# Banks of PSUM dealt out anew in a fused attention and expert kernel: four for scores and pieces, three single ones for maxima, and maxima of two heads side by side

## What was changed

Scores and pieces get banks 0 to 3. The maxima get banks 4, 5 and 6 as three single banks in turn: each maxima matmul is now an item of its own, with its own reduce over 512 elements; `maxima` gets a further axis for the two key halves, and `split_max` first takes the larger of the two (stored negated, so with `min`), one more VectorE operation for each pair. The order in a unit is one list of items; there are four: plain units, mixed units (with a piece), units before the first score, and the last ones. In mixed units a piece is cut into four parts. The bias matmul moves from bank 3 to 5, and the two results for the ranks share one bank.

```diff
-STEPS = ((0, 0, 1, 0), (0, 1, 1, 1), (1, 0, 0, 0), (1, 1, 0, 1))
-LAST_STEPS = ((0, 0, 1, 0), (0, 1, 0, 0), (1, 0, 1, 1), (1, 1, 0, 1))
+PLAIN = (("max", 0, 0), ("score", 1, 0), ("max", 0, 1), ("score", 1, 1), ("max", 1, 0), ("score", 0, 0), ("max", 1, 1), ("score", 0, 1))
+MIXED = (("max", 0, 0), ("score", 1, 0), ("piece", 0, 0), ("score", 1, 1), ("piece", 0, 1), ("max", 1, 0),
+         ("max", 0, 1), ("piece", 1, 0), ("score", 0, 0), ("piece", 1, 1), ("score", 0, 1), ("max", 1, 1))
+ALONE = (("max", 0, 0), ("max", 1, 0), ("max", 0, 1), ("max", 1, 1))
+LAST = (("score", 1, 0), ("score", 0, 0), ("score", 1, 1), ("score", 0, 1))
...
+def items_of(u):
+    items = MIXED if u in EXPERT_AT else LAST if u >= LAST_S else ALONE if u < 0 else PLAIN
+    return [i for i in items if not (i[0] == "score" and not 0 <= u < U) and not (i[0] == "max" and u >= LAST_S)]
...
-    last = {bank: (bank - 3, None) for bank in range(3)}
+    last = {bank: (bank - 4, None) for bank in range(4)}
...
-            last.update({bank: (newest + bank / 8, "maxima") for bank in (4, 5, 6)})
+            last.update({bank: (newest + bank / 8, "maxima") for bank in (5, 6)})
...
         def x_bank(i):
-            return 3 + 2 * (i % 2) if i <= last_max else 3
+            return 4 + i % 3 if i <= last_max else 4
...
-            def reduce(x, h):
-                i = X_NO["max", x, h]
+            def reduce(x, h, k):
+                i = X_NO["max", x, h, k]
...
-                dve.tensor_reduce(maxima[:, p % 2, qt, h:h + 1], ps[:, x_bank(i):x_bank(i) + 2, :].rearrange("p a k -> p (a k)"), AX.X, ALU.max,
-                                  negate=True).then_inc(x_read, 1)
+                dve.tensor_reduce(maxima[:, p % 2, qt, h, k:k + 1], ps[:, x_bank(i), :], AX.X, ALU.max, negate=True).then_inc(x_read, 1)
...
+                dve.tensor_tensor(larger[:, s], maxima[:, s, :, :, 0], maxima[:, s, :, :, 1], ALU.min).then_inc(m_step, 1)
+                dve.wait_ge(m_step, 2 * p + 1)
...
-                elif i >= 2:
-                    pe.wait_ge(x_read, i - 1)
+                elif i >= 3:
+                    pe.wait_ge(x_read, i - 2)
...
-            def expert_half(job, c, h):
+            def expert_part(job, c, h, part):
                 r = slice(64 * h, 64 * h + 64)
-                if h == 0:
-                    bank = s_room(job, c)
-                else:
-                    bank = BANK_OF[job, c]
+                if (h, part) == (0, 0):
+                    s_room(job, c)
+                if (h, part) == (1, 0):
                     pe.wait_ge(half_done, HALF_NO[job, c] + 1)
...
             for u in UNITS:
-                for n, (mh, k, sh, q) in enumerate(steps_of(u)):
+                for n, (kind, a, b) in enumerate(items_of(u)):
...
+                    if kind == "max":
+                        find_max(u + LX, a, b)
+                    if kind == "score":
+                        score(u, a, b)
+                    if kind == "piece":
+                        expert_part(*EXPERT_AT[u], a, b)
```

More of the change, by code:

```diff
@@ L100, in numbers @@
                     plain(job)
[L101 to L107, removed]
-            else:
[L109 to L112, removed]
+            if kind == "score":
+                plain(("score", u, a, b))
+            if kind == "max":
+                x_no["max", u + LX, a, b] = len(x_no)
+            if kind == "piece" and (a, b) == (0, 0):
+                opened.append(EXPERT_AT[u])
+            if kind == "piece" and (a, b) == (1, 1):
+                filled.append(EXPERT_AT[u])
         if u in EXPERT_AT:
@@ L655, in _ @@
                     gate_exp()
-                for n, (_, _, h, q) in enumerate(steps_of(u)):
+                for n, (kind, h, q) in enumerate(items_of(u)):
                     for job in CHUNK_AT.get((u, n), ()):
                         take_chunk_job(*job)
-                    if 0 <= u < U:
+                    if kind == "score":
                         weights(u, h, q)
@@ L922, in _ @@
                 if 0 <= u + LX < U:
-                    for h in range(2):
-                        reduce(u + LX, h)
+                    for kind, h, k in items_of(u):
+                        if kind == "max":
+                            reduce(u + LX, h, k)
                     if (u + LX) % KT == KT - 1:
@@ L1019, in _ @@
             pe.wait_ge(bv_ready, 1)
-            pe.matmul(ps[:, 3, 0:E], bv_bc[:, :], wo[:, :], start=True, stop=True).then_inc(bo_ps, 1)
+            pe.matmul(ps[:, 5, 0:E], bv_bc[:, :], wo[:, :], start=True, stop=True).then_inc(bo_ps, 1)
             for _ in range(BRIDGE):
@@ L1037, in ranks @@
                 pe.matmul(ps[:, bank, 0:NE * NT], ones[:, :], chosen[:, :, :].rearrange("p e n -> p (e n)"), start=True, stop=True)
-                pe.matmul(ps[:, bank + 1, 0:NE * NT], before[:, :], chosen[:, :, :].rearrange("p e n -> p (e n)"),
+                pe.matmul(ps[:, bank, NE * NT:2 * NE * NT], before[:, :], chosen[:, :, :].rearrange("p e n -> p (e n)"),
                           start=True, stop=True).then_inc(x_filled, 1)
@@ L1074, in find_max @@
                     pe.wait_ge(pads_ready, 4 * NQ + 2 * max(p - NQ + 1, 0))
[L1075 to L1081, removed]
+                bank = x_room(X_NO["max", x, h, k])
+                pe.matmul(ps[:, bank, :], t[r, 0, qt * P:(qt + 1) * P], t[r, 1, k * CH:(k + 1) * CH],
+                          start=True, stop=True).then_inc(x_filled, 1)
             def weigh(v):
@@ L1120, in expert_half @@
                         t, s = c - 2, c % 2
-                        if h == 0:
+                        if (h, part) == (0, 0):
                             pe.wait_ge(dn_in[s], 16 * (t // 2 + 1))
                             pe.wait_ge(hid_ready, t + 1)
[L1124 to L1127, removed]
+                        mm = pe.matmul(ps[:, bank, P:P + E], hid[r, s, part * P:(part + 1) * P], dn_w[r, s, part, :],
+                                       start=(h == 0 and part == 0), stop=(h == 1 and part == 1 and c >= TILES))
+                    if c < TILES and part == 1:
                         if h == 0:
@@ L1133, in expert_half @@
                     s, a = c % 2, ("gate", "up").index(job)
-                    if h == 0:
+                    if (h, part) == (0, 0):
                         pe.wait_ge(gu_in[s], 32 * (c // 2 + 1))
                         pe.wait_ge(s_read, s_taken("rows", c))
[L1137 to L1140, removed]
+                    mm = pe.matmul(ps[:, bank, part * P:(part + 1) * P], gu_w[r, s, a, part * P:(part + 1) * P], xg_T[r, s, :],
+                                   start=(h == 0 and part == 0), stop=(h == 1 and part == 1))
+                if part == 1:
+                    mm.then_inc(half_done if h == 0 else s_filled, 1)
             def turn_attn(b, a):
```

51 lines of the change are left out of this document (16 added, 35 removed).

## The program it belongs to

```
q, k, v  = xn Wq + bq, xn Wk + bk, xn Wv + bv      # 16 heads of 8 channels
attn     = softmax(q k^T / sqrt(8)) v ; out = attn Wo + bo
logits   = xn router_w^T                           # 8 experts, the best 2 per token
g        = sigmoid(top 2) / (their sum + 1e-10)
out     += sum over the 2: g * (silu(xn w_gate) * (xn w_up)) w_down    # 128 -> 256 -> 128
```

## Baseline

| | |
|---|---|
| median of 3 runs | 952.06 us (952.04 to 952.18) |
| profiled execution | 947.52 us, its span 945.8 us |
| TensorE (PE) busy, share of the span | 896.3 us, 95% |
| weight loads (PEld) | 515.2 us, 54% |
| VectorE (DVE) | 711.2 us, 75% |
| ScalarE (ACT) | 712.3 us, 75% |
| GpSimd (POOL) | 478.9 us, 51% |
| chain that ended last | PE 70%, DVE 14%, ACT 12%, issue 4% |
| first score, first and last unit with a piece | 83.4 us, unit 28 and unit 247 |
| stage in which VectorE's chain is unbroken but for one gap of 0.59 us | 66.47 to 166 us, 25 pairs of reduces |

### Profiler output for the unedited kernel

How to read it: one execution, slowest core, us unless ns; L and a number is a source line. 1 busy time by engine, 2 the same in 40 slices (tenths; PEclk the granted TensorE clock), 3 DMA queues, 4 the chain that set the end, 5 groups by cost and what they waited for, 6 DMA issues and landing times.

```text
span 945.8 us, 19820 instructions
## 1 busy us (share of the span) xinstructions
PE 896.3 (95%) x6773; PEld 515.2 (54%) x6773; DVE 711.2 (75%) x837; ACT 712.3 (75%) x1525; POOL 478.9 (51%) x678
## 2 busy tenths in 40 slices
PE   8997767999999999999999999999999999999997
PEld 7654222455555655555555655555555655565542
DVE  7479999777777677777777677777777777777744
ACT  2643546688788888788888888887888888888886
POOL 7141080226556556566565546565665655655430
PEclk9996889999999999999999999999999999999999
DMA  6765130223323233333332233333322333332216
GB/s 180 157 223 170 49 70 23 66 55 75 80 66 65 66 79 80 80 76 79 67 72 66 65 86 76 84 74 76 71 67 70 78 74 81 77 83 52 50 16 178
DMA packets 86196, 78.01 MB, mean 82 GB/s; under 512 B 11416, under 2 KB 75680, under 8 KB 86064
## 3 DMA queue, kind: packets, MB, share of 16 engines
q1 hardware_dynamic: 72416, 66.49, 25.5%
q0 software_dynamic: 12672, 9.59, 7.8%
q10 hardware_dynamic: 1008, 0.66, 0.3%
HBM read 56.65 MB, written 21.69 MB: 83 GB/s over the span
## 4 chain that ended last, share of the span: by engine, by line
PE 70%; DVE 14%; ACT 12%; issue 4%; DMA 0%; ACTq 0%; DVEq 0%
PE ps L1095 23%; PE ps L1066 15%; PE ps L1078 14%; ACT probs L586 9%; DVE maxima L872 6%; PE ps L1138 6%; PE ps L1125 4%; PE ps L1130 2%; PE ps L1108 2%; PE ps L977 1%; DVE attn L895 1%; DVE xnT L854 1%; DVE recip L890 1%; PE ps L1153 1%; DVE stage L845 1%
## 5 line engine op out<-in xcount | busy, mean ns | idle before, releaser
L872 DVE TENSOR_REDUCE maxima<-ps 128x1 f32<-128x1024 f32 x512 | 603.2, 1218 | 176.3 <-PE ps L1078 175.6
L586 ACT ACTIVATE probs<-ps 128x512 f32<-128x512 f32 x1024 | 560.3, 600 | 166.6 <-PE ps L1066 164.6
L1066 PE MATMUL ps<-qk 64*128 64x512 f32 x1024 | 426.7, 473 | 8.7 <-ACT probs L586 2.0
L1078 PE MATMUL ps<-qk 64*128 64x512 f32 x1024 | 336.2, 438 | 24.6 <-DVE maxima L872 22.1
L1078 PEld LDWEIGHTS ps<-qk 64*128 64x128 f32 x1024 | 168.6, 188 | 226.0 <-DVE maxima L872 162.8
L1095 PE MATMUL ps<-probs,v_all 128*9 128x512 f32 x2048 | 270.6, 601 | 1.7 <-ACT o_sb L592 1.1
L481 POOL DMA_INDIRECT acc<-result,idx x72 | 119.3, 1656 | 161.5 <-issue 152.4
L1066 PEld LDWEIGHTS ps<-qk 64*128 64x128 f32 x1024 | 168.8, 186 | 51.7 <-ACT probs L586 46.6
L1138 PE MATMUL ps<-xg_T,gu_w 64*128 64x128 f32 x1152 | 190.8, 286 | 0.0
L1138 PEld LDWEIGHTS ps<-xg_T,gu_w 64*128 64x128 f32 x1152 | 156.9, 186 | 5.4 <-ACT y_acc L651 0.5
L467 POOL TENSOR_TENSOR gxu<-gu 128x256 f32<-128x256 f32 x72 | 53.0, 735 | 107.3 <-ACT gu L627 106.8
(11 more groups left out here) (149 smaller groups left out, 602.0 us busy)
## 6 DMA issues: line engine op xcount, KB each, us to landing
gu_w<-L_ffn_w_gate SPq DMA_DIRECT2D x72, 128.0 KB, 2.1
gu_w<-L_ffn_w_up SPq DMA_DIRECT2D x72, 128.0 KB, 2.1
dn_w<-L_ffn_w_down SPq DMA_DIRECT2D x72, 128.0 KB, 2.2
qk<-q_parts SPq DMA_DIRECT2D x126, 64.0 KB
qk<-k_parts SPq DMA_DIRECT2D x126, 64.0 KB
k_parts<-stage SPq DMA_DIRECT2D x23, 256.0 KB, 3.4
q_parts<-stage SPq DMA_DIRECT2D x16, 256.0 KB, 3.4
rows<-x_sb SPq DMA_DIRECT2D x1, 2112.0 KB, 10.7
```

The source lines that it names most:

```text
L586: act.activation(probs[:, u % NPB, q, h, :], ps[:, BANK_OF[job], :], ACT.Exp).then_inc(s_read, 1)
L872: dve.tensor_reduce(maxima[:, p % 2, qt, h:h + 1], ps[:, x_bank(i):x_bank(i) + 2, :].rearrange("p a k -> p (a k)"), AX.X, ALU.max, negate= ...
L1066: pe.matmul(ps[:, bank, :], t[r, 1, kt * P:(kt + 1) * P], t[r, 0, q * CH:(q + 1) * CH], start=True, stop=True).then_inc(s_filled, 1)
L1078: mm = pe.matmul(ps[:, x_bank(i) + k, :], t[r, 0, qt * P:(qt + 1) * P], t[r, 1, k * CH:(k + 1) * CH], start=True, stop=True)
```

## Measured

Run time went down by 4.3%.

The changed kernel takes **909.72 us** (median of 4 runs, 908.43 to 912.01) against 952.05 for the kernel before beside it (949.23 to 952.18, 4 runs): a ratio of 0.9565 [0.9536, 0.9593].

A forecast was written before the change was run, and what follows sets the result against it. Bound taken: a TensorE-ScalarE round trip per unit with three banks, VectorE up to some 164 us. Terms -21.6 + 3.2 + 1.9 + 3.2 + 0.8 - 2.9 - 0.5 = -15.9 from 952.06 gave 936 us, range 922 to 955.

The forecast's parts named there:

- The walk: Mixed units link by link on both array halves: gate and up 2.94 us against 3.14, rows 3.28 against 3.18.
- Part 1: Mixed units, 28 to 244: a fourth score bank removes one exponential's wait, 0.10 us a unit over 216 units, -21.6 us.
- ScalarE's copy: Copying accumulated output once in eight units delays the first exponential some 0.4 us and the weighing 0.18: +3.2 us.
- The split: One more VectorE operation per maxima pair delays the last maximum: 0.07 a pair, +1.9 us; in VectorE's stage +0.8.
- Part 2: Halved reduces: 0.60 us each in a row, +0.135 a unit; +3.2 us while VectorE sets the pace, no new gap.
- Part 3: Ahead of the first score, maxima of two heads side by side save 0.22 us in each of 13 pairs: -2.9.
- Part 4: Some nine plain units after VectorE's stage go from 2.65 to 2.6 us: -0.5; bias, ranks and tail count nothing.
- The signs named beforehand: Gate units 2.9 us, rows about 3.3, no fourth-score wait for ScalarE, reduces 0.60, first stage unchanged within 3 us.
- Late weights: Rival: one matmul on the upper half in each mixed unit starts 0.11 late, 23 us, giving 959; chance 0.14.
- VectorE as the limit: Rival: reduces at 0.68 us lengthen VectorE's first stage and splits hold back the last maximum, giving 953; chance 0.12.
- ScalarE late in every unit: Rival: ScalarE 0.4 us late in every mixed unit, so the fourth score waits as before, giving 958; chance 0.07.

The follow-up runs named there:

- the halved maximum: Changed kernel, but the last maxima matmul of each mixed unit computes 256 of its 512 columns: 889.22 us, 0.9348 of the kernel before.
- the last-score order: Changed kernel with four maxima banks up to unit 22, both upper maxima early in rows units, and the last score last in gate and up units: 900.06 us.
- the old order: Changed kernel's banks, but mixed units in the order of the kernel before, with piece halves in one go and scores last: 961.79 us.

## Looking back

### Why the prediction was right and wrong

**Right in its mechanism.** Scores that waited for two exponentials were what ended a unit; with a fourth bank they wait no more, TensorE itself is late next, and the last maximum behind the piece's second half ends the unit. The runs with three score banks and with the halved maximum show the two sides of that. The walk gave each link up to 1.43 us to within 0.01.

**The step that failed is the sum of Part 1**: -21.6 + 3.2 + 1.9 = -16.5 for units 28 to 244, measured -44.85. The missing -28.35 breaks up in two, and in 1.6 us that only say that the units before are a little longer in the median (3.145, 3.152 and 3.185) than the 3.14 and 3.18 read from one of each.

*The last link, counted twice* (-15.8). I added 0.11 from the last pass to the last maximum, and then 0.43 from the maximum to the weighing: 0.54. Here it is 498.60 to 499.03, 0.43 in all. The loads of the changed kernel show why, beside one of the run with the last-score order:

```profile
498.49 0.19 PEld L1138 LDWEIGHTS ps<-xg_T,gu_w 64*128 64x128 f32 x1
498.60 0.19 PEld L1081 LDWEIGHTS ps<-qk 64*128 64x128 f32 x1
```

```profile
505.76 0.19 PEld L1084 LDWEIGHTS ps<-qk 64*128 64x128 f32 x1
```

The maximum's weights load from 498.60, beside the last pass, and its record begins at 498.63, inside its own load. The score from which I took 0.43 was of that sort too, with a record of 0.49 where others have 0.39. A record that starts within its load holds the 0.1 that I had already put ahead of it. In the run with the last-score order the last score's load is over (505.95) when its record begins (505.99): that record is 0.39 long, and the weighing follows 0.33 after its start. So gate and up units became 2.85 and not 2.94, rows 3.24 and not 3.28: 144 x 0.09 + 72 x 0.04 = 15.8 us. This is read from the records; no run moved that load alone.

*What happens once in eight units* (-10.9). What units take beyond the median of their kind sums to 37.4 us before and 31.7 after: -5.8, where the prediction had +5.1 and left the output transposes as they were.

- The units behind the transposes lost 0.22 of their excess, 27 x 0.22 = -5.9. As the run with the old order shows, the order did that.
- ScalarE's copy, forecast at +3.2, costs nothing: the units behind it show no excess. Before, the up units there were 0.12 longer and the gate units 0.02: -1.4 in all.
- Up units ahead of the copy are 0.23 longer in seven of nine cases, +1.7 in all. In the one that starts at 509.16 the piece's second half begins 1.25 after the start instead of 0.99, and ScalarE's copy comes 2 us later, so the copy is not the reason. What is, I do not know:

```profile
510.41 0.37 PE L1138 MATMUL ps<-xg_T,gu_w 64*128 64x128 f32 x1
```

```profile
512.39 0.60 ACT L595 ACTIVATE o_sb<-ps 128x512 f32<-128x512 f32 x1
```

- The split is seen in rows units, 0.11 in their median; the units behind it are +0.8 in all, in place of 1.9. The last -1.0 is scattered over the other units.

**Part 2** held in its price: four reduces of the match stage take 2.48 on the chain, the last one its full 0.68, so 0.60 each, as worked out from the earlier trace rows; and the stage's pairs with their splits cost between 3.3 and 3.9, where the sum had 4.0.

```profile
147.22 2.48 DVE maxima L875 x4
149.71 1.13 DVE xnT L857
```

The estimate from the Trainium skill (VectorE: DVE Perf Modes, "The TRN2 errata") was 0.66 per half. This trace has 0.68 as the length of one reduce (mean of 1024) and 0.60 from one to the next in a row, and the stage pays the second.

What failed in Part 2 is the sentence that TensorE fills three banks in VectorE's other work, "so no new gap is counted". Three single banks are 1.8 us of reduces, two pairs were four reduces' worth, and while TensorE does scores and weighings VectorE ran dry: 2.63 us.

**Part 3** -2.9, measured -2.56, and -2.40 when undone. **Part 4** -0.5, measured +1.30. Plain units of the changed kernel take 2.68, not 2.6, on this chain:

```profile
176.71 0.44 PE ps L1081
...
177.18 0.70 DVE maxima L875
...
177.92 0.49 PE ps L1081
...
178.42 0.98 PE ps L1096 x8
```

The first reduce starts 0.54 us after the unit's first matmul (176.64), as counted. But its bank is free when its full 0.70 is over, not after the 0.60 at which reduces follow each other: the fourth maximum starts at 1.28, not 1.2. The same 0.08 was missing in the expectation of the last-score order. Against the 2.65 of before that is 0.3 for nine units. Of the rest no term spoke: the first weighing behind mark 3 stands 2.30 behind it (before: 1.27), the unit behind a split takes 3.03 (before: 2.65), the one behind the row indices 7.06 (before: 6.75), and unit 28, which already has a piece, gives back 0.45. With four maxima banks and three for scores this last part took 30.91, as before.

**The signs named beforehand** held, but for one: gate and up units near 2.9, rows units longer than before and near 3.3, reduces at 0.60 in a row; but the first stage grew by 5.85, where 3 was the bound.

**The rivals.** Late weights: the last maximum is recorded at 0.47 in nearly every unit, so its load is late and did not run ahead, and yet each unit is shorter than forecast; the 0.1 was in the link already. VectorE as the limit: not in the steady stage (86% busy, the chain's 12% is the first stage), but the old order and the last-score order show how near it is; its first reduce sets the earliest time of the fourth maximum. ScalarE late in every unit: no; its exponentials follow the scores, and not even the copy once in eight is seen. It may be near, though: in the run with the halved maximum the up units behind the copy take 2.93 to 2.94 where others take 2.73.

### What to carry to other kernels

When a unit is walked on paper, take a link's length from a record in the same state: a matmul whose weights load late is 0.1 us longer in the trace, and that 0.1 must not stand in the gap ahead of it too. Likewise the step at which operations follow each other is not the time after which the first one's bank is free. Count banks in units of the consumer's time: three half-size banks are less lead than two full ones, and it is paid in the stage that the consumer paces, not in the one for which the banks were moved; a bank can change its owner between stages. And where a bank is short, the instruction that waits for it belongs where nothing is queued behind it.

### What was not expected of the hardware

A VectorE operation of 16 elements per partition, the first of the new split, took 1.49 us in one place, against 0.22 in the mean of its 32. VectorE's and GpSimd's timelines, first of the changed kernel, then of the kernel before:

```profile
139.02 1.49 DVE L884 TENSOR_TENSOR larger<-maxima 128x16 f32<-128x16 f32 x1
```

```profile
135.59 4.89 POOL L428 TENSOR_TENSOR stage<-stage,row_b 128x2304 bf16<-128x2304 bf16 x1
```

```profile
137.51 1.62 DVE L882 TENSOR_SCALAR m_parts<-maxima 128x16 int32<-128x16 int32 x1
```

```profile
134.21 4.89 POOL L425 TENSOR_TENSOR stage<-stage,row_b 128x2304 bf16<-128x2304 bf16 x1
```

It ended 0.03 us after GpSimd's long operation did (140.51 and 140.48); in the kernel before the first operation of the same split did so too (139.13 and 139.10). All eleven traces of this study show it, with GpSimd's operation ending anywhere from 138.8 to 148.4 us: in the ten with the new split VectorE's takes 1.49 each time and ends 0.03 later. The reduce just ahead of it, which reads PSUM, had its usual length beside the same operation. So the small operation's end follows GpSimd's; no run moved GpSimd's operation alone, and why it follows is not shown.
